# A two-layer graph network: VectorE's t parts ahead of the low half of the transposed prepared tile

**Trace summary.** One profiled execution on the slowest core, in us unless ns is written; L12 is line 12 of the kernel. 1 busy time (PEld: TensorE's weight loads), 2 busy tenths in 40 slices (PEclk: granted clock), 3 DMA queues, 4 the chain that ended last, 5 costly groups with the idle time before them and its releaser, 6 DMA issues.

```text
span 993.9 us, 17630 instructions
## 1 busy us (share of the span) xinstructions
PE 940.1 (95%) x4614; PEld 790.7 (80%) x4614; DVE 570.6 (57%) x1491; ACT 501.3 (50%) x1058; POOL 289.3 (29%) x289
## 2 busy tenths in 40 slices
PE   4787799999999999999999999999999999999998
PEld 4776688878878788888888887788888888888886
DVE  5996777667677676656666655453333433334342
ACT  5986566666656665445454554443343433333331
POOL 4776143433434334344443442111111100000000
PEclk9877899999999999999999999999999999999999
DMA  8995689889998987556565555675666655555552
GB/s 234 320 331 158 200 286 309 306 294 299 306 320 287 310 302 237 173 153 171 171 190 169 171 158 181 181 222 182 187 188 187 193 169 160 170 162 168 168 156 75
DMA packets 181210, 213.73 MB, mean 215 GB/s; under 512 B 13616, under 2 KB 116016, under 8 KB 178992
## 3 DMA queue, kind: packets, MB, share of 16 engines
q1 hardware_dynamic: 154816, 167.36, 55.8%
q10 hardware_dynamic: 26352, 45.88, 12.9%
HBM read 145.04 MB, written 68.16 MB: 215 GB/s over the span
## 4 chain that ended last, share of the span: by engine, by line
PE 84%; issue 5%; ACT 3%; POOL 3%; DVE 2%; DMA 1%; ACTq 1%; SPq 0%; DVEq 0%; POOLq 0%
PE psAcc L490 21%; PE psAcc L492 21%; PE psAcc L491 21%; PE psG L461 3%; PE psA L392 3%; PE psG L463 2%; PE psG L462 2%; PE psZ L423 2%; POOL colacc L918 2%; PE psA L404 1%; ACT yTh L640 1%; PE psW L364 1%; POOL n_rs L910 1%; PE psW L363 1%; PE psAcc L504 1%
## 5 line engine op out<-in xcount | busy, mean ns | idle before, releaser
L550 ACT ACTIVATE Lh<-C 128x512 fp32r<-128x512 f32 x256 | 161.4, 631 | 286.3 <-PE psAcc L492 236.2
L490 PE MATMUL psAcc<-Xh,Lh 128*128 128x512 f32 x512 | 208.0, 406 | 5.4 <-DVE Xl L777 4.7
L492 PE MATMUL psAcc<-Xh,Ll 128*128 128x512 f32 x512 | 201.9, 394 | 0.0
L491 PE MATMUL psAcc<-Xl,Lh 128*128 128x512 f32 x512 | 201.5, 394 | 0.0
L490 PE MATMUL psAcc<-Yh,Lh 128*128 128x512 f32 x512 | 200.9, 392 | 0.0
L492 PE MATMUL psAcc<-Yh,Ll 128*128 128x512 f32 x512 | 200.3, 391 | 0.0
L491 PE MATMUL psAcc<-Yl,Lh 128*128 128x512 f32 x512 | 200.0, 391 | 0.0
L721 DVE TENSOR_TENSOR Ll<-C,Lh 128x512 fp32r<-128x512 f32 x128 | 90.8, 711 | 143.6 <-ACT Lh L550 143.5
L490 PEld LDWEIGHTS psAcc<-Xh,Lh 128*128 128x128 f32 x512 | 97.7, 191 | 23.7 <-issue 6.3
L492 PEld LDWEIGHTS psAcc<-Xh,Ll 128*128 128x128 f32 x512 | 97.1, 190 | 21.3
L492 PEld LDWEIGHTS psAcc<-Yh,Ll 128*128 128x128 f32 x512 | 96.1, 188 | 20.2
(11 more groups left out here) (124 smaller groups left out, 1469.8 us busy)
## 6 DMA issues: line engine op xcount, KB each, us to landing
C<-at_dram SPq DMA_DIRECT2D x128, 256.0 KB, 2.7
at_dram<-AT SPq DMA_DIRECT2D x16, 1088.0 KB, 5.5
R<-in_adj SPq DMA_DIRECT2D x64, 256.0 KB, 6.4
C<-in_adj SPq DMA_DIRECT2D x64, 256.0 KB, 4.8
s_dram<-C ACTq DMA_DIRECT2D x64, 256.0 KB, 4.3
g_dram<-g ACTq DMA_DIRECT2D x32, 512.0 KB, 4.2
C<-s_dram SPq DMA_DIRECT2D x64, 256.0 KB, 3.7
xe<-in_x SPq DMA_DIRECT2D x32, 256.0 KB, 3.7
```

Source lines behind the costliest of these rows:

```text
L490: mm(acc, lh, rh[:, k, :], start=k == 0, stop=False)
L491: mm(acc, lh, rl[:, k, :], start=False, stop=False)
L492: mm(acc, ll, rh[:, k, :], start=False, stop=c < L1 and k == NB - 1).then_inc(used, 1)
L550: A(Lh[:, q, :], C[:, q, :], ACT.Relu if s.c < L1 else ACT.Copy).then_inc(lhi, 1)
```

**Starting point.**

- median of 3 runs: 996.67 us (994.24 to 996.7)
- profiled execution, its own time / span: 995.62 us / 993.9 us
- TensorE matmul / weight load, busy: 940.1 us (95%) / 790.7 us (80%)
- VectorE / ScalarE / GpSimd, busy: 570.6 (57%) / 501.3 (50%) / 289.3 us (29%)
- chain that ended last: PE 84%, issue 5%, ACT 3%, POOL 3%
- 117 to 395 us (278.00 us): PE 267.67, DVE 199.49, ACT 170.08, POOL 105.21 us; granted clock 1.00; DMA share 0.88, 296 GB/s

**Reference program.**

```python
def layernorm(x): return (x - mean(x)) / sqrt(var(x) + 1e-5)      # last axis
# x: (8, 2048, 128) f32, adj: (2048, 2048) f32
h = maximum(layernorm(x), 0)
# layer 0
A = relu((adj + adj.T) * 0.5);  D = sum(A, axis=1)
L = eye(N) - d[:, None] * A * d[None, :]           # d = D ** -0.5, 0 where D <= 0
x = x + relu(einsum('nm,bmo->bno', L, h @ W0))
# layer 1
h = maximum(layernorm(x), 0)
g = [h @ W1[k] for k in range(3)]
x = x + diag(adj) * g[0] + triu(adj, 1) @ g[1] + tril(adj, -1) @ g[2] + bias
```

**Change tried.** In a step, VectorE's list has the t parts for b = 0 and 1 (and the wait on GpSimd's bias add before them) ahead of yTl and not behind it. Both exist only in steps 2 to 15; elsewhere the list is what it was. No instruction is added or removed.

```diff
                 if c < LAST - 1:
                     split_lo(nxt, 1)
-                if c < NB:
-                    wait(dve, yThi, t.of(1, 1))
-                    V.tensor_tensor(yTl[:, :], psZ[:, :], yTh[:, :].bitcast(F32), ALU.subtract).then_inc(yTlo, 1)
                 if 2 <= c < L1 + 2:
                     wait(dve, xb_ok, t.of(1, -1))
                     t_out(t, 0)
                     t_out(t, 1)
+                if c < NB:
+                    wait(dve, yThi, t.of(1, 1))
+                    V.tensor_tensor(yTl[:, :], psZ[:, :], yTh[:, :].bitcast(F32), ALU.subtract).then_inc(yTlo, 1)
                 if c < NB - 1:
                     sum_T(nxt, 2)
```

**Outcome.** Run time went down by 1.4%.

The changed kernel takes 982.13 us (median of 4 runs, 979.68 to 983.39), the kernel before 996.35 us (4 runs, 994.24 to 996.7): a ratio of 0.9859, 95% interval 0.9833 to 0.9884. The profiled execution took 983.39 us, its span is 981.7 us.

The account below looks back on a forecast made before the run. TensorE was taken to bound steps 2 to 15; 13 waits of about 0.85 us gave 11 us, less what comes back, so 10 us off 996.7: 986.5 us predicted, range 983.5 to 992.5.

Parts of the forecast that it names:

- What bounds the steps: Steps 2 to 15, first layer: TensorE bounds; almost all its idle time is waiting for ScalarE's g copy, 9.1 us.
- That the t parts fit into VectorE's idle time: Steps 2 to 15: two t parts, 0.60 us together, fit VectorE's 0.92 us idle; yTl still starts right behind yTh.
- The size of the loss: TensorE's third psG product, waiting for the g copy: 13 times about 0.85 us, 11 us to gain.
- What comes back: Transposes need hTl at block 11 without slack, ScalarE's second half advances only 0.4 us: 11 us becomes 10.
- The strongest way to the other side: Steps 2 to 15: transfers, busy 0.88, can't follow 5% shorter steps; queues stall, about 1000 us; slower 0.03.

Follow-up runs that it names:

- before, again: The kernel before, with nothing edited, executed once more for a second trace: 997.05 us.
- changed, again: The changed kernel run once more with nothing edited: 983.79 us (median of 5 runs), ratio 0.9868 to the kernel before.
- changed, third: The changed kernel, with nothing edited, executed once more for a third trace: 983.88 us.

**Why the prediction had the mechanism right and the size too small.**

The main cause is TensorE's wait, in 13 steps of the first half of layer 0, for a product buffer that ScalarE had not emptied because VectorE computed yTl (the low half of the transposed prepared tile) ahead of the t part (VectorE's read of that buffer) that ScalarE's copy waits for. There are four such products a step and two buffers, so the third product waits for the first one's copy. With the two t parts ahead of yTl, TensorE's listed wait for that copy (the g copy) fell from 9.1 us in 13 times to nothing, and steps 2 to 15 took 241.0 to 242.0 us in three traces against 253.3 and 253.4 us in two: 11.9 us between the means. Every stage outside these steps differs between the kernels by no more than between executions of one kernel.

All of the 11.9 us lies in three places of these steps, by the starts of TensorE's matmuls (sums in us; the first three rows over the 13 steps 2 to 14, the fourth over steps 2 to 15):

| part | before | before, again | changed | changed, again | changed, third |
|---|---|---|---|---|---|
| last matmul of block 14 to the third product | 14.12 | 14.16 | 2.95 | 2.94 | 2.94 |
| third product to the fourth | 8.20 | 8.20 | 6.80 | 6.81 | 6.81 |
| fourth product to block 15 | 6.88 | 6.82 | 7.06 | 7.05 | 7.05 |
| last matmul of block 11 to the xp transposes | 6.21 | 6.32 | 7.31 | 6.58 | 6.36 |
| everything else | 217.86 | 217.86 | 217.87 | 217.82 | 217.87 |

- **What bounds the steps: right.** The prediction said that TensorE's wait for the g copy is almost all of its idle time there. With VectorE's order as before and only the third and fourth products put one block later, 8.8 us came back (244.53 us for steps 2 to 15), so it is TensorE's wait that costs.
- **That the t parts fit into VectorE's idle time: right.** In step 11 its idle time ahead of yTl fell from 0.92 to 0.41 us, and in 13 of the 14 steps yTl still starts 0.03 us after the end of yTh, the high half that it waits for. In step 15 the t parts hold it up until 1.26 us after, and TensorE has no wait from that. VectorE's list is worked off in order, as the traces show: in the kernel before, the t part whose products were done by 312.9 us started at 315.22 us, behind yTl. The Trainium skill, "PSUM — Partial Sum Buffer", section "Engine vs sequencer instructions", says that the queues of VectorE, ScalarE and GpSimd are strictly first in, first out; the trace agrees. With VectorE made to wait for yTh ahead of the t parts, 5 us of the gain were lost (246.62 us); with only one t part ahead, 4 us (245.73 us), since then the fourth product waits.
- **The size of the loss: the step that failed.** The prediction counted each wait up to the start of the third product, 13 times about 0.85 us, 11 us. For that part it was right: 11.2 us were measured (14.1 us fell to 2.9). But it put what comes after the wait at nothing. The third product needed 0.62 to 0.64 us up to the fourth after a wait and 0.52 us without one, 1.4 us over the 13 steps, of which the fourth gave back 0.2: 1.2 us for the restart, 12.4 us in all. Of step 11, in the kernel before, where the third product's first matmul starts at 316.11 us:

```profile
316.10 0.19 PEld L461 LDWEIGHTS psG<-Wh,hTh 128*128 128x128 f32 x1 [1.17 <-ACT g L585]
...
316.73 0.35 PE L461 MATMUL psG<-Wh,hTh 128*128 128x384 f32 x1
```

In the changed kernel, where it starts at 307.82 us and the fourth product at 308.35 us:

```profile
307.60 0.19 PEld L461 LDWEIGHTS psG<-Wh,hTh 128*128 128x128 f32 x1
```

The weight load of that matmul waits too: it starts 0.01 us ahead of the matmul after the wait, 0.22 us ahead without it. That this is the restart's price is likely, but no run tells it from other causes. With only one t part ahead, the price went with the wait to the fourth product, 1.2 us again.

- **What comes back: 1 us was set aside, and half of it was taken.** The prediction feared for the xp transposes at block 11, since the second half of ScalarE's step would move forward by only 0.4 us. It moved by 0.5 us against block 14 (its first copy of that half, Lh, 1.55 us after the start of block 14's last matmul in step 11 before, 1.05 us after), while the step became 1.0 us shorter. But the 0.5 us that it then lagged were taken up by ScalarE's own idle time early in the next step, which the prediction left out. Before and after, step 12:

```profile
323.18 0.60 ACT L540 ACTIVATE AT<-psA 128x512 f32<-128x512 f32 x1 [1.75 <-PE psA L392]
```

```profile
314.82 0.60 ACT L540 ACTIVATE AT<-psA 128x512 f32<-128x512 f32 x1 [1.24 <-PE psA L392]
```

So the pitch at block 11 (from the start of its last matmul to that of the first transpose) rose by 0.04 to 1.1 us in all, 0.5 us between the means. The 1.1 us are two steps of one execution: 0.53 us in step 2, with ScalarE idle for 0.43 us late in step 1, ahead of the first step that the change touches, and 0.49 us in step 4, with a late load.

- **The strongest way to the other side**, transfers that can't follow a shorter step, showed only in small. The DMA share rose from 0.88 to 0.92, and VectorE waited for the load of xe (rows of the input x) 3.0, 1.6 and 2.8 us in all in three traces of the changed kernel, 0.4 and 1.1 us in two of the kernel before. Most of that lay in VectorE's slack. The longest, 1.86 us in step 4, came together with a pitch at block 11 of 0.97 us, where the kernel before had 0.48 and 0.55 us; a wait of 1.34 us in the same step of another execution left it at 0.55 us. So VectorE waits longer for loads, and that took some 0.5 us of the gain in one execution of three. The row, from VectorE's timeline of the first of these executions:

```profile
179.80 0.69 DVE L840 TENSOR_TENSOR x<-x,xe 128x512 f32<-128x512 f32 x1 [1.86 <-DMA xe<-in_x]
```

- **The range.** The stage alone gives 11.9 us, or about 984.5 us from 996.35, which lies inside the range. That the first four runs came out at 982.13 us, below its low end of 983.5 us, takes 2 us more. They fit the spread between executions, since the start of step 0 alone stood between 97.9 and 100.4 us and steps 32 and 33 took between 32.1 and 34.2 us, in traces of either kernel; but the fastest runs have no trace, so this part is argued and not shown. Five more runs gave 983.79 us against 996.0, a gain of 12.2 us and inside the range; all runs of both rounds together give 13.0 us. So the centre was some 2 us too slow for want of the restart and for half of what was set aside, the low end left no room for the spread, and on which side of it a median of four runs falls is luck.

**What to carry to other kernels.**

In an engine's list that is worked off in order, work whose inputs are there belongs ahead of work that still waits, above all where another engine waits for its result: it then runs in time that the engine idles anyway. Follow every buffer of such a chain, since advancing one of two only moves the wait to the second. And size a wait by the starts of the instructions around it, up to where the usual pitch is back, not by the idle time that a list of waits gives: here the list said 9.1 us, and the steps became 11.9 us shorter.

**What the runs showed of the hardware.**

- A matmul that starts after a wait of TensorE has a price beside the wait: the third product's first matmul took 0.44 us after the wait and 0.33 us without, and it was 0.62 to 0.64 us, not 0.52 us, from the third product to the fourth. Its weight load, which starts 0.22 us ahead of it without a wait, started 0.01 us ahead of it then.
- On VectorE an instruction that nothing holds up starts before the one ahead of it has ended (a t part 0.61 us after the start of a yTl that lasts 0.69 us), while one that another engine releases starts a little after that engine's end (yTl 0.03 us after yTh; in the run that waited for yTh ahead of the t parts, the first t part 0.13 us after it in ten steps and 0.03 to 0.04 us in three). Taking the lengths of the rows for gains made an expectation 2.3 us too large.
- TensorE's granted clock stood at 0.50, the lower of its two levels (1.2 GHz), for 3.4 us in steps 32 and 33 in one execution of the kernel before and not in the other. Ahead of it TensorE had waited 2.2 us for ScalarE and then worked on at the full clock; in the other execution it waited 1.7 us there, and in the changed kernel 1.1 to 2.0 us in three, and the clock stayed at 1.00. The two steps took 34.15 us with the low clock and 32.62 us without; the second has a wait of 1.3 us that the first lacks, so the difference is not the clock's price alone.
